# Two graph attention layers on one core: the first two turns of the pipeline written out in another order

### Which function is being tuned?

```python
def L0(x, mask):                      # 8 heads of 64
    h = (x - mean(x)) * rsqrt(var(x) + 1e-5) * gamma + beta
    q, k, v = split(h @ w_qkv.T, 3)
    scores = where(mask | eye, q @ k.T * 64**-0.5, -1e9)
    return softmax(scores) @ v @ w_out.T + b_out
def L1(x, mask):                      # 4 heads of 64
    sim = where(mask, (x @ Wq) @ (x @ Wk).T * 64**-0.5, -max)
    return softmax(sim) @ (x @ Wv) @ Wo + bo
h = maximum(layernorm(x), 0); x = x + L0(h, adj)
h = maximum(layernorm(x), 0); x = x + L1(h, adj)
```

### What does the change do?

Turns -1 and 0 leave the loop on ACT, DVE, POOL and PE and are written out, and turn 1 gets another order of some jobs; from turn 2 on the order of every engine is as before. The semaphores of the low parts become one for each part of the weights. In the part written out:

- PE makes qk0 pair 2 before the first scores, scores of step 1 between v0's two jobs, the turned input of graph 1 (turn0) ahead of the attention of step 0, and qk0 of graph 1 ahead of the turned probabilities of step 1. In turn 1 it runs out0 ahead of qk0 pair 2 and turn1 behind v0.
- DVE takes the moments and relu of graph 1 before it drains the first qk0 jobs, and the second moments among the first scores.
- ACT makes the high parts of W0's values, WO0 and W1 between its first jobs; WO1's are made in turn 1.
- POOL, instead of DVE, makes the low parts of W0 pairs 1 and 3; those of the values follow, and those of WO0 and W1 come behind the probabilities of step 1.
- The first h0T goes from DVE to ACT and back in two halves.
- The load of graph 1's input is issued ahead of the weights WO0, W1 and WO1, as soon as graph 0's input is read.

Cut to its core:

```diff
@@ gpsimd
+            scale0(0)
+            pool.wait_ge(w_low[0], 1)
+            weights_low(1)
+            pool.wait_ge(relu_written, 2)
+            weights_low(3)
+            weights_low(W0_V)
+            for h in range(HEADS):
+                normalize(0, h)
+            scale0(1)
+            normalize(1, 0)
+            normalize(1, 1)
+            add_bias0(0)
+            normalize(1, 2)
+            normalize(1, 3)
+            pool.wait_ge(h0T_low, 2)
+            weights_low(WO0_ALL)
+            weights_low(W1_ALL)
-            for n in range(FIRST_TURN, G):
+            for n in range(1, G):
...
@@ scalar
+            for p in W0_QK:
+                weights_high(p)
+            job(FIRST_TURN, ("turn0", 0))
+            weights_high(W0_V)
+            job(FIRST_TURN, ("qk0", 0))
+            weights_high(WO0_ALL)
+            job(FIRST_TURN, ("qk0", 1))
+            weights_high(W1_ALL)
+            job(0, ("qk0", 2))
+            exps(0, 0)
+            exps(0, 1)
+            job(0, ("qk0", 3))
+            exps(0, 2)
+            exps(0, 3)
+            job(0, ("v0", 0))
+            exps(1, 0)
+            job(0, ("v0", 1))
+            for h in range(HEADS):
+                copy_turned(0, h)
+            exps(1, 1)
+            job(0, ("turn0", 0))
+            exps(1, 2)
+            attended_high(0)
+            exps(1, 3)
+            job(0, ("qk0", 0))
+            job(0, ("qk0", 1))
+            for h in range(HEADS):
+                copy_turned(1, h)
...
@@ vector
+            norm0_x_moments(0)
+            norm0_x(0)
+            norm0_relu(0)
+            norm0_apply(0)
+            weights_low(0)
+            job(FIRST_TURN, ("turn0", 0))
+            h0_low(FIRST_TURN)
+            weights_low(2)
+            make_mask0(0)
+            norm0_x_moments(1)
+            norm0_x(1)
+            job(FIRST_TURN, ("qk0", 0))
+            job(FIRST_TURN, ("qk0", 1))
+            take_scores(0, (0, 1, 2))
+            invert(0, 0)
+            take_scores(0, (3,))
+            job(0, ("qk0", 2))
+            invert(0, 1)
+            job(0, ("qk0", 3))
+            invert(0, 2)
+            norm0_relu(1)
+            invert(0, 3)
+            take_scores(1, (0, 1, 2, 3))
+            norm0_apply(1)
+            invert(1, 0)
+            job(0, ("turn0", 0))
+            invert(1, 1)
+            h0_low(0)
+            attended_low(0)
+            invert(1, 2)
+            invert(1, 3)
+            make_mask0(1)
+            job(0, ("qk0", 0))
+            job(0, ("qk0", 1))
...
@@ tensor
+            job(FIRST_TURN, ("turn0", 0))
+            warm(WARM[1])
+            job(FIRST_TURN, ("qk0", 0))
+            job(FIRST_TURN, ("qk0", 1))
+            job(0, ("qk0", 2))
+            score(0)
+            job(0, ("qk0", 3))
+            job(0, ("v0", 0))
+            score(1)
+            job(0, ("v0", 1))
+            turn_probs(0)
+            job(0, ("turn0", 0))
+            attend(0)
+            job(0, ("qk0", 0))
+            job(0, ("qk0", 1))
+            turn_probs(1)
-            for n in range(FIRST_TURN, G):
+            for n in range(1, G):
                 S = STEPS * n
                 attend(S - 2)
                 score(S)
-                job(n, ("qk0", 2))
-                job(n, ("out0", 0))
+                if n == 1:
+                    job(n, ("out0", 0))
+                    job(n, ("qk0", 2))
+                else:
+                    job(n, ("qk0", 2))
+                    job(n, ("out0", 0))
...
-                job(n, ("turn1", 0))
+                if n > 1:
+                    job(n, ("turn1", 0))
                 job(n, ("v0", 0))
                 job(n, ("v0", 1))
+                if n == 1:
+                    job(n, ("turn1", 0))
```

More of the change, by code:

```diff
@@ L130, in graph_attention @@
         W0_V, WO0_ALL, W1_ALL, WO1_ALL = range(4, 8)
-        LATE = [W0_V, WO0_ALL, W1_ALL, WO1_ALL]
+        HIGH_ORDER = [0, 1, 2, 3, W0_V, WO0_ALL, W1_ALL, WO1_ALL]
         parts = [(pair_columns(w0_raw, p), pair_columns(w0_hi, p), pair_columns(w0_lo, p)) for p in range(PAIRS0)] + [
@@ L205, in graph_attention @@
         w_high = sem("w_high")
-        w_low = sem("w_low")
-        w_low_late = sem("w_low_late")
+        w_low = [sem(f"w_low{c}") for c in range(len(parts))]
         x_stats = sem("x_stats")
@@ L226, in graph_attention @@
         mask1_written = sem("mask1_written")
+        first_h0T_written = sem("first_h0T_written")
+        first_h0T_high = sem("first_h0T_high")
         h0T_low = sem("h0T_low")
@@ L255, in one_turn @@
             def one_turn(n):
-                if exists(n + 1):
+                if exists(n + 1) and n != 0:
                     wait_if(sp, relu_written, clamp(n + 1))
@@ L266, in one_turn @@
                 if n == FIRST_TURN:
+                    sp.wait_ge(relu_written, 1)
+                    sp.dma_start(x_in[:, :, :], x_d[1]).then_inc(x_loaded, 16)
                     sp.dma_start(wo0_raw, wo0.rearrange("(k p) c -> p k c", p=P)).then_inc(w_loaded[WO0_ALL], 16)
@@ L300, in weights_low @@
                 raw, hi, lo = parts[part]
-                pool.wait_ge(w_high, part + 1)
-                pool.tensor_tensor(lo, raw, hi.bitcast(F32), ALU.subtract).then_inc(w_low_late, 1)
+                pool.wait_ge(w_high, HIGH_ORDER.index(part) + 1)
+                pool.tensor_tensor(lo, raw, hi.bitcast(F32), ALU.subtract).then_inc(w_low[part], 1)
             def normalize(S, h):
@@ L369, in _ @@
                 scale0(n + 1)
-                if n == FIRST_TURN:
-                    weights_low(W0_V)
-                    weights_low(WO0_ALL)
                 normalize(S, 2)
@@ L382, in _ @@
                 normalize(S, 3)
-                if n == 0:
-                    weights_low(W1_ALL)
+                if n == 1:
                     weights_low(WO1_ALL)
@@ L437, in job @@
                     return
+                if name == "turn0" and n == FIRST_TURN:
+                    for k in range(K):
+                        if k < K - 1:
+                            act.wait_ge(first_h0T_written, k + 1)
+                        else:
+                            act.wait_ge(job_drained[b], drained(n, j))
+                        last = act.activation(h0T_hi[:, k, :], h0T[:, k, :], ACT.Copy)
+                        if k < K - 1:
+                            last.then_inc(first_h0T_high, 1)
+                    last.then_inc(high_written, 1)
+                    return
                 if name == "turn0":
@@ L461, in _ @@
                 exps(S, 1)
-                if n == 0:
-                    job(n, ("qk0", 3))
                 exps(S, 2)
                 exps(S, 3)
[L466 to L469, removed]
+                if n > 1:
+                    for h in range(HEADS):
+                        copy_turned(S - 1, h)
+                job(n, ("qk0", 3))
                 S = STEPS * n + 1
                 attended_high(S - 2)
-                job(n, ("turn1", 0))
+                if n > 1:
+                    job(n, ("turn1", 0))
                 exps(S, 0)
@@ L489, in _ @@
                 S = STEPS * n + 2
[L490 to L494, removed]
+                if n == 1:
+                    weights_high(WO1_ALL)
                 attended_high(S - 2)
@@ L502, in _ @@
                     copy_turned(S - 1, h)
-                if n == FIRST_TURN:
-                    weights_high(W0_V)
                 job(n, ("qk0", 0))
                 exps(S, 3)
-                if n == FIRST_TURN:
-                    weights_high(WO0_ALL)
                 job(n, ("qk0", 1))
-                if n == 0:
-                    weights_high(WO1_ALL)
             S = STEPS * G - 1
@@ L540, in weights_low @@
                 raw, hi, lo = parts[part]
-                dve.wait_ge(w_high, part + 1)
-                dve.tensor_tensor(lo, raw, hi.bitcast(F32), ALU.subtract).then_inc(w_low, 1)
+                dve.wait_ge(w_high, HIGH_ORDER.index(part) + 1)
+                dve.tensor_tensor(lo, raw, hi.bitcast(F32), ALU.subtract).then_inc(w_low[part], 1)
             def take_scores(S, heads):
@@ L588, in find_moments, with norm0_x_moments @@
                 last.then_inc(moments_done, 1)
-            def norm0_x(g):
+            def norm0_x_moments(g):
                 if not exists(g):
@@ L595, in norm0_x @@
                 find_moments(x_in, 0, x_stats, x_moments, g)
+            def norm0_x(g):
+                if not exists(g):
+                    return
                 dve.wait_ge(x_moments, g + 1)
@@ L657, in job @@
                                                  beta_col[:, k:k + 1], ALU.mult, ALU.add)
+                        if n == FIRST_TURN and k < K - 1:
+                            last.then_inc(first_h0T_written, 1)
                     last.then_inc(job_drained[b], 1)
@@ L673, in h0_low @@
                 if not exists(n + 1):
+                    return
+                if n == FIRST_TURN:
+                    for k in range(K):
```

(49 more changed lines are left out.)

### Where does the old version spend its time?

How to read it: one execution, slowest core, us unless ns; L and a number is a source line. 1 busy time by engine, 2 the same in 40 slices (tenths; PEclk the granted TensorE clock), 3 DMA queues, 4 the chain that set the end, 5 groups by cost and what they waited for, 6 DMA issues and landing times.

```text
span 1132.4 us, 28354 instructions
## 1 busy us (share of the span) xinstructions
PE 1111.1 (98%) x9912; PEld 983.1 (87%) x9912; DVE 857.2 (76%) x3044; ACT 825.1 (73%) x2377; POOL 575.2 (51%) x654
## 2 busy tenths in 40 slices
PE   8799999999999999999999999999999999999996
PEld 7688988888888888888988888989898989898975
DVE  7677877777877777877787777787777778777753
ACT  5587777777777777777777777777777867677864
POOL 5545454545454545454545454555555455555442
PEclk9999999999999999999999999999999999999999
DMA  5001011111011111011111011110011110011000
GB/s 165 22 25 34 4 34 32 34 34 34 4 34 32 34 34 34 4 34 32 34 34 29 9 34 32 34 34 23 15 32 34 34 34 14 24 32 34 23 13 20
DMA packets 47756, 34.86 MB, mean 31 GB/s; under 512 B 19456, under 2 KB 46848, under 8 KB 47616
## 3 DMA queue, kind: packets, MB, share of 16 engines
q1 hardware_dynamic: 47328, 33.04, 10.1%
q10 hardware_dynamic: 288, 0.00, 0.0%
HBM read 24.64 MB, written 8.39 MB: 29 GB/s over the span
## 4 chain that ended last, share of the span: by engine, by line
PE 94%; ACT 2%; DVE 2%; issue 0%; POOL 0%; DMA 0%; POOLq 0%; DVEq 0%
PE jobs L857 48%; PE attended L807 15%; PE head L849 14%; PE head L832 13%; PE jobs L929 3%; ACT probs L414 1%; ACT probsT L423 0%; DVE h L628 0%; DVE stats L583 0%; DMA x_in<-in_x 0%; DVE mask L685 0%; DVE h0T_lo L676 0%; DVE attn_lo L576 0%; POOL probs L309 0%; DVE h0T L656 0%
## 5 line engine op out<-in xcount | busy, mean ns | idle before, releaser
L309 POOL TENSOR_TENSOR probs<-probs,inverse 128x512 f32<-128x512 f32 x384 | 409.1, 1080 | 468.3 <-DVE inverse L570 468.2
L414 ACT ACTIVATE probs<-probs,shift 128x256 f32<-128x256 f32 x768 | 380.7, 499 | 94.1 <-DVE shift L559 94.1
L559 DVE CUSTOM_DVE_ANT_0 probs<-head,mask 128x256 f32<-128x256 f32 x768 | 275.6, 418 | 0.7 <-PE head L832 0.6
L423 ACT ACTIVATE probsT<-head 128x512 f32<-128x512 f32 x384 | 195.4, 590 | 3.5 <-PE head L849 3.2
L807 PE MATMUL attended<-probsT,values 128*64 128x256 f32 x1536 | 187.0, 386 | 0.5 <-ACT probsT L423 0.5
L849 PE MATMUL head<-identity,probs 128*128 128x128 f32 x1536 | 185.6, 274 | 0.4 <-POOL probs L309 0.4
L849 PEld LDWEIGHTS head<-identity,probs 128*128 128x128 f32 x1536 | 172.8, 141 | 6.0 <-POOL probs L309 0.9
L857 PE MATMUL jobs<-h0T_hi,weights_hi 128*128 128x256 f32 x512 | 153.4, 300 | 3.6 <-DVE h0T_lo L676 3.3
L807 PEld LDWEIGHTS attended<-probsT,values 128*64 128x64 f32 x1536 | 101.4, 136 | 55.6 <-issue 0.9
L414 ACT ACTIVATION_READ_ACCUMULATOR probs<-probs,shift 128x1 f32 x768 | 145.7, 190 | 0.0
L857 PE MATMUL jobs<-h0T_lo,weights_hi 128*128 128x256 f32 x512 | 145.3, 284 | 0.0
(11 more groups left out here) (75 smaller groups left out, 2456.7 us busy)
## 6 DMA issues: line engine op xcount, KB each, us to landing
x_in<-in_x SPq DMA_DIRECT2D x32, 256.0 KB, 3.1
x_again<-in_x SPq DMA_DIRECT2D x32, 256.0 KB, 3.5
out_x<-y SPq DMA_DIRECT2D x32, 256.0 KB, 2.2
adj<-in_adj SPq DMA_DIRECT2D x64, 64.0 KB, 2.5
weights<-in_w SPq DMA_DIRECT2D x8, 128.0 KB, 3.3
weights<-in_w SPq DMA_DIRECT2D x1, 768.0 KB, 8.0
weights<-in_w SPq DMA_DIRECT2D x1, 512.0 KB, 5.9
weights<-in_wo SPq DMA_DIRECT2D x1, 512.0 KB, 6.5
```

What stands on the lines that cost most here:

```text
L309: pool.tensor_tensor(head, head, inverse[:, S % 2, h, :].unsqueeze(2).to_broadcast([P, T, N]), ALU.mult).then_inc(probs_written, 1)
L414: last = act.activation(head, head, ACT.Exp, bias=shift[:, S % 2, h, t:t + 1], scale=-1.0, accum_out=sums[:, S % 2, h, t:t + 1])
L423: act.activation(probsT[:, h, :, :], head_bank[h][:, :].rearrange("p (t n) -> p t n", t=T), ACT.Copy).then_inc(probsT_written, 1)
L559: last = dve.tensor_tensor_reduce(out=probs[:, k, h, t, :], in0=head_bank[h][:, t * N:(t + 1) * N], in1=mask[:, t, :], scale=-SCALE, scala ...
```

### How fast was the old version?

| | |
|---|---|
| median of 3 executions | 1134.52 us (1132.51 to 1135.35) |
| the profiled execution's own time | 1134.22 us |
| its span | 1132.4 us |
| PE busy | 1111.1 us (98%) |
| DVE busy | 857.2 us (76%) |
| ACT busy | 825.1 us (73%) |
| POOL busy | 575.2 us (51%) |
| share of PE in the chain that ended last | 94% |
| PE busy from 100 to 135 us, granted clock | 35.00 us, 1.00 |

### Did it help?

The kernel needs nearly the same time, 0.25% less.

| | before | changed |
|---|---|---|
| median of 8 executions | 1133.49 us | 1130.66 us |
| lowest to highest | 1132.36 to 1135.35 | 1129.76 to 1131.31 |
| ratio, 95% interval | | 0.9975 (0.9964 to 0.9985) |
| span of the profiled execution | 1132.4 us | 1128.0 us |
| PE busy | 1111.1 us | 1109.1 us |

The change made the kernel faster by 0.25%, about 2.8 us, where I had forecast 8 us. The changed kernel's profiled execution (1129.76 us) is the fastest of its eight, and that of before (1134.22 us) lies 0.7 us above the median, so the 4.4 us between the two spans flatter the change by about 1.6 us; times and ratios are compared by the medians.

The account below looks back on a forecast made before the run. TensorE was taken to bound the kernel, with only the opening able to pay: 4 us of waits, 1.3 at turn1, 1.7 of clock and 1 at the start, 8 us in all, giving 1126.5 us, range 1122.5 to 1131.0.

Parts of the forecast that it names:

- 4 us of waits: TensorE in 30 to 40 us: 4 of 4.6 idle us, tied to graph 1's turned input, come back through its earlier norm.
- 1.7 of clock: TensorE's clock from 40 to 60 us: 1.7 of the 2.3 us lost to low clock come back.
- 1 at the start: Start of the kernel: 1 us saved from h0T in halves and qk0 pair 2 ahead of the scores.
- Step 1's attention: In the opening: predicted to start at about 36 us, against 42.36 us before.
- the 10 us that I had given: Graph 1's norm in the opening: the change was to bring it forward by some 10 us.
- ScalarE as the new limit: Opening: eight heads of exponentials, about 0.98 us each, with copies and high parts fill ScalarE from 18 to about 34.5 us.
- TensorE's waits shrink into small ones; nothing of the removed work returns later.: TensorE after the change: only small waits left, and none of the removed work back later; no size of its own.
- v0 in front of turn1: Turn 1: v0 placed ahead of turn1 gets back TensorE's 1.3 us wait for layer 1's norm.
- The way to a slower kernel: Opening: early ScalarE high parts and GpSimd-stretched VectorE delay step 1 and out0; about 1138.5 us; slower by over 0.3%: 0.04.

### Why the prediction missed

The kernels side by side. Each ratio is taken against executions of the kernel before on the same chips, whose median was between 1133.38 and 1134.04 us:

| opening | jobs of turn 1 | median us | ratio (95%) |
|---|---|---|---|
| old | old | 1133.49 | 1 |
| old | new | 1138.18 | 1.0047 (1.0032 to 1.0062) |
| new | new (the change) | 1130.66 | 0.9975 (0.9964 to 0.9985) |
| new | old | 1125.26 | 0.9930 (0.9916 to 0.9945) |
| new, graph 1's norm late | old | 1129.52 | 0.9971 (0.9961 to 0.9982) |

**The main cause.** The change is two changes of opposite sign. The written-out turns -1 and 0 save 0.70%, by the ratio about 7.9 us (with turn 1 left as it was the kernel took 1125.26 us). The new orders of turn 1 cost about 5 us: 0.45 points of ratio on the new opening (0.9975 against 0.9930), 0.47 on the old one (1138.18 us with them alone). The sum is the 0.25% measured. The 5 us are a wait of TensorE of 4.3 us before the second half of the scores of graph 1's step 1, 45.4 to 49.7 us, and a clock of 0.52 in the 5 us behind it: 4.3 - 1.8 (the waits of 0.5 and 1.3 us that the old orders have there) + 2.4 (for the clock) = 4.9 us. Two of the new orders make the wait together. TensorE makes out0 ahead of qk0 pair 2, so ScalarE's high part of pair 2 comes late, and behind it, each in the order of its engine's program, the exponentials, GpSimd's scaling of probabilities, the scale of layer 1's norm, and the norm. And VectorE now drains qk0 pair 3, which the scores need, only behind that norm.

**The opening: right, and a little too small.** Its terms of the forecast, 4 us of waits, 1.7 of clock and 1 at the start, make 6.7 us; it saved 7.9. I had forecast that the 4.6 us idle in 30 to 40 us would mostly come back, since graph 1's norm moves forward. They did: TensorE is busy for 9.84 of those 10 us. Part of the wait only moved ahead, though: 1.2 us on the same low part of the turned input now stand at 29 us, in front of that stretch. From 20 to 40 us TensorE was idle for 5.6 us before and for 1.3 after, so 4.4 us came back. Step 1's attention starts at 34.99 us (forecast 36, before 42.36). At the start the 1 us is there too: TensorE begins the scores of step 1 at 20.99 us (before 20.84) with v0's first job, about 1.5 us of work, already behind it. With graph 1's norm put back behind the scores, and GpSimd's low parts of pair 3 behind the first mask, the kernel took 1129.52 us instead of 1125.26. The norm came forward by 5.2 us (applied at 25.6 instead of 30.8 us), not by the 10 us that I had given; that size was off and mattered little. ScalarE as the new limit, which I had expected to cap the gain, did not hold TensorE up in this stretch: the only wait from 20 to 35 us is the one of 1.2 us at 29 us, and it ended with VectorE's low part; ScalarE began the high part ahead of it 0.03 us after its input was written.

**Where it failed: "TensorE's waits shrink into small ones; nothing of the removed work returns later."** I counted the wait that turn 1 would be rid of (1.3 us for the norm), put what its new orders might make wait at nothing, and did not follow it through the engines' programs. What they make wait measured 4.3 us and 2.4 us of clock behind it. Two of the three orders do it together. With VectorE draining qk0 pair 3 ahead of the norm again, and nothing else changed back, the wait was 2.5 us and the kernel took 1127.58 us; with qk0 pair 2 ahead of out0 again on TensorE and VectorE it was 3.4 us and 1128.49 us; with both it was 0.5 us and 1125.50 us. The trace of before could have shown it: VectorE drained pair 3 at 52.40 us and applied the norm at 53.18 us, and the norm took 2.16 us, so whatever is put behind the norm comes more than 2 us later, while TensorE's scores had waited for that very drain (0.5 us).

That each engine serves its instructions in the order of its program is what ties the four engines into one chain here: ScalarE was idle for 2.90 us up to 43.05 us, though VectorE had taken the scores of three more heads by 41.1 us; their exponentials stood behind the high part that it waited for. The Trainium skill says of it, in "PSUM — Partial Sum Buffer", section "Engine vs sequencer instructions", that the queues of ScalarE, VectorE and GpSimd are strict first-in, first-out; this trace agrees, by that idle time.

**v0 in front of turn1: 1.3 us expected, nothing got.** The wait on the norm went away and another of 1.3 us took its place, on layer 1's turned low part, which VectorE takes behind the scores. With the other two orders put back, the kernel took 1125.26 us with turn1 ahead of v0 and 1125.50 with v0 ahead.

**The clock: 1.7 of 2.3 us expected, about nothing got.** Before, about 0.9 and 1.4 us were lost to the low clock from 40 to 60 us; in the changed kernel it is (1 - 0.52) x 5.00 = 2.4 us from 50 to 55 us alone. Without the wait all of it comes back: with both orders restored the clock is 1.00 in every stretch from 30 to 100 us.

**The way to a slower kernel** that I had named (GpSimd's low parts stretching VectorE, ScalarE's high parts before the first exponentials) did not happen. Its mechanism did show in another place: layer 1's norm took 2.17 us for its two instructions while GpSimd scaled probabilities beside it (1.04 us each), before the change (2.16 us) as after it, where layer 0's norm, two instructions of the same kind and size, took 0.73 us with GpSimd at rest; and here those 2.17 us stood in the chain. The Trainium skill's "SBUF — State Buffer", section "SBUF: two separate sides", states that VectorE in some of its modes and GpSimd take turns at one port pair, each holding it for a whole instruction; the trace agrees in so far as each of the two took 1.12 us beside GpSimd's 1.04 us. No run here changed it alone.

### What carries over to other kernels?

- A reordering in several places is several changes; time each on its own. Here a gain of 7.9 us and a loss of 5 us showed as 2.8 us, and "faster" hid the loss.
- When a job moves back on one engine, follow in every other engine's program what stands behind the instruction that consumes it. A special case in the old code ("if n == 1, drain pair 3 first") can be a hint that someone met that wait; look at the row it protected before dropping it.
- If a long wait is left in a kernel bound by TensorE, add to its price the slow clock that may follow: here 4.3 us of wait cost about 5 us against a kernel that still had 1.8 us of waits in that place.

### What the chip showed that I had not expected

Waits of about the same size did not cost the same clock. In the changed kernel's wait of 4.3 us the clock fell, and stood at 0.50 from 48 to 54 us, the last 1.7 us of the wait and 4.3 us of work behind it. After 3.4 us of waiting (qk0 pair 2 alone put back ahead of out0) it was 0.53 in 50 to 55 us of the profiled execution, at a mean clock of 0.995; the three others of that kernel had 0.996 to 0.997. After 2.5 us at one place (qk0 pair 3 alone drained ahead of the norm again) it stayed 1.00. In the kernel before, two waits of 0.5 and 1.3 us around 54 us were followed by 0.66 in 55 to 60 us.

```profile
50.00:55.00 5.00, 3.62 (x39) 3.07 (x37) 4.31 (x10) 1.66 (x6) 3.30 (x5) 1.00 0.02 3
55.00:60.00 5.00, 4.60 (x15) 3.84 (x16) 4.51 (x21) 2.52 (x8) 2.07 (x3) 0.66 0.00 0
```

With the new opening and turn 1's old orders the same two waits of 0.5 and 1.3 us, around 47 us, were followed by 1.00.

```profile
45.00:50.00 5.00, 3.20 (x29) 2.51 (x26) 4.88 (x13) 1.28 (x4) 4.05 (x4) 1.00 0.00 0
50.00:55.00 5.00, 5.00 (x40) 4.68 (x39) 4.45 (x22) 4.48 (x13) 2.65 (x5) 1.00 0.00 0
```

What decides between the two was not tested. Single executions of one kernel differ in it as well: the opening with the late norm ran between 1128.69 and 1132.34 us, with a mean clock of 0.993 in the profiled one (1131.47 us) and 0.997 in another (1129.38 us).
